# Routed rows of a mixture of experts in pairs of 64-row halves, one expert a half

### What is the reference?

```python
route_prob = softmax(xt @ Ws + bs)
p, routes = max(route_prob), argmax(route_prob)
h = gelu(einsum('td,edf->tef', xt, W1) + b1)      # 192 -> 768, nine experts
out = einsum('tef,efd->ted', h, W2) + b2          # 768 -> 192
common, sel = out[:, 0], out[t, routes[t]]
final = where(routes == 0, common * (p / p), p * sel + (1 - p) * common)
```

### What does the change do?

The packed array is cut into halves of 64 rows, each expert beginning at a multiple of 64: at most 43 halves, in 22 pairs of 128 rows. The two halves of a pair may have different experts. Up weights of all experts are loaded to SBUF once, after attention, and the weights of each half are copied from there to a fixed place, by VectorE for the first half and ScalarE for the second. Down weights of a pair's second half are fetched from HBM for each pair. Each up matmul of 128 weight columns and 128 tokens becomes four of 64 weight columns and 64 tokens; each down matmul of 128 tokens becomes two of 64. The up bias is added by VectorE, one instruction a half, and the GELU is one instruction a pair. TensorE's register loads of the experts of the next down projections stand behind the first chunk of a unit's last down. Pairs are taken by twos, the last two one by one.

```diff
-GROUPS = (TOKENS + (EXPERTS - 1) * (P - 1)) // P
+HALF = P // 2
+HALVES = (TOKENS + (EXPERTS - 1) * (HALF - 1)) // HALF
+PAIRS = (HALVES + 1) // 2
+GROUPS = 2 * PAIRS
+EXPERT_HALVES = TOKENS // HALF
+UNITS = [(n, n + 1) for n in range(0, PAIRS - 2, 2)] + [(PAIRS - 2,), (PAIRS - 1,)]
...
-        W1R = [cut(WCOLS) for _ in range(RING)]
-        XTF = [cut(2 * P) for _ in range(RING)]
-        XF = [cut(ROW) for _ in range(RING)]
-        YR = [cut(D) for _ in range(RING)]
-        BASE = [cut(D) for _ in range(4)]
+        W1ALL = cut(EXPERTS * WCOLS)
+        W1 = W1ALL[:, 0:WCOLS]
+        HB = [cut(DFF) for _ in range(2)]
+        HT = [sb(f"HT{i}", DFF) for i in range(2)]
         HTR = HT + [cut(DFF) for _ in range(2)]
+        WUP = [XN2T[:, i * WCOLS:(i + 1) * WCOLS] for i in range(4)] + [QK[:, i * WCOLS:(i + 1) * WCOLS] for i in range(4)]
+        WDOWN = [XN2[:, i * W2_COLS:(i + 1) * W2_COLS] for i in range(3)] + [H[:, 0:W2_COLS]]
+        marks[0] = 0
+        def cut_k(n):
+            a = 2 * TOKENS + marks[0]
+            marks[0] += n
+            assert marks[0] <= 2 * TOKENS, marks
+            return QK[:, a:a + n]
+        XTF = [cut_k(2 * P) for _ in range(RING)]
+        XF = [cut_k(ROW) for _ in range(RING)]
+        YR = [cut_k(D) for _ in range(RING)]
+        BASE = [cut_k(D) for _ in range(4)]
...
+        def up_weights(n, h):
+            return WUP[n % RING * 2 + h]
+        def halves_of(n):
+            return range(2 if 2 * n + 1 < HALVES else 1)
+        def halves_before(n):
+            return min(2 * n, HALVES)
...
-            def load_group_up(n):
-                if n >= RING:
-                    sp.wait_ge(f1_done, 2 * (TILES + n - RING + 1))
-                expert = sp.value_load(GROUP_EXPERT[0:1, n:n + 1], min_val=0, max_val=EXPERTS - 1)
-                load_up(W1R[n % RING], expert, w1_in[n % RING])
-            sp.wait_ge(groups_ready, 1)
-            for n in range(2):
-                load_group_up(n)
+            def load_down_weights(n):
+                if 2 * n + 1 < HALVES:
+                    if n >= RING:
+                        sp.wait_ge(y_done, TILES + 2 * (n - RING + 1))
+                    elif n == RING - 1:
+                        sp.wait_ge(base_ready, TILES)
+                    expert = sp.value_load(GROUP_EXPERT[0:1, 2 * n + 1:2 * n + 2], min_val=0, max_val=EXPERTS - 1)
+                    sp.dma_start(WDOWN[n % RING], w2[:, bass.ds(expert * W2_COLS, W2_COLS)]).then_inc(down_w_in[n % RING], 16)
+            sp.wait_ge(pv_done, FOURS)
+            sp.wait_ge(h_plus_xn, TILES)
+            for r in range(2):
+                sp.wait_ge(v_stored[r], 16 * (TILES // 2))
+            for e in range(1, EXPERTS):
+                load_up(e, e + 1, up_w_in)
             for t in range(BASES_FIRST):
                 store_base(t)
-            for n in range(2, RING):
-                load_group_up(n)
             sp.wait_ge(scattered, 16 * TILES)
             for n in range(2):
                 load_group(n)
             sp.dma_start(SLOT_ROWS[:, :].rearrange("p (g w) -> p g w", w=2),
                          packed.rearrange("(g p) w -> p g w", p=P)[:, :, D:ROW]).then_inc(slot_rows_in, 16)
+            sp.wait_ge(groups_ready, 1)
             for n in range(2, RING):
                 load_group(n)
+            for n in range(2):
+                load_down_weights(n)
             for t in range(BASES_FIRST, TILES):
                 store_base(t)
-            for n0 in range(RING, GROUPS, 2):
-                pair = range(n0, min(n0 + 2, GROUPS))
-                for n in pair:
-                    load_group(n)
-                for n in pair:
-                    load_group_up(n)
+            for n in range(2, PAIRS):
+                if n + 2 < PAIRS and n + 2 >= RING:
+                    load_group(n + 2)
+                load_down_weights(n)
...
-            def group_up(ns):
-                for n in ns:
-                    pe.wait_ge(w1_in[n % RING], 48 * (n // RING + 1))
-                    pe.wait_ge(ffn_xt, n + 1)
-                    if n == 1:
-                        pe.wait_ge(y_used, TILES)
-                    up_wide(TILES + n, XTF[n % RING], W1R[n % RING], group_banks(n), TILES + n - 2 if n != 1 else None)
-                for n in ns:
-                    up_rest(XTF[n % RING], W1R[n % RING], group_banks(n))
-            def group_down(n):
-                expert = pe.value_load(GROUP_EXPERT[0:1, n:n + 1], min_val=0, max_val=EXPERTS - 1)
+            def group_wide(n):
+                pe.wait_ge(ffn_xt, n + 1)
+                if n == 0:
+                    pe.wait_ge(gelu_done, 2 * TILES)
+                elif n == 1:
+                    pe.wait_ge(y_used, TILES)
+                else:
+                    pe.wait_ge(half_biased, halves_before(n - 1))
+                banks, x = group_banks(n), XTF[n % RING]
+                for h in halves_of(n):
+                    pe.wait_ge(up_w_copied[h], n + 1)
+                    for c in range(FC):
+                        g, at = c // (FC // 2), c % (FC // 2) * P
+                        for b in range(2):
+                            pe.matmul(half(banks, g)[b * HALF:(b + 1) * HALF, at + h * HALF:at + (h + 1) * HALF],
+                                      up_weights(n, h)[:, c * P + b * HALF:c * P + (b + 1) * HALF], x[:, h * HALF:(h + 1) * HALF],
+                                      start=h == 0 and at == 0, stop=False, skip_group_check=True)
+            def group_narrow(n):
+                banks, x = group_banks(n), XTF[n % RING]
+                for h in halves_of(n):
+                    for c in range(FC // 2):
+                        at = c * P
+                        for b in range(2):
+                            for g in range(2):
+                                rows = slice(g * DB, g * DB + DB)
+                                last = pe.matmul(half(banks, g)[b * HALF:(b + 1) * HALF, at + h * HALF:at + (h + 1) * HALF],
+                                                 up_weights(n, h)[rows, DFF + at + b * HALF:DFF + at + (b + 1) * HALF],
+                                                 x[rows, P + h * HALF:P + (h + 1) * HALF],
+                                                 start=False, stop=True, skip_group_check=True)
+                                if c == FC // 2 - 1 and b == 1:
+                                    last.then_inc(half_up_done, 1)
+            def first_expert(n):
+                return pe.value_load(GROUP_EXPERT[0:1, 2 * n:2 * n + 1], min_val=0, max_val=EXPERTS - 1)
+            def group_down(n, expert, then_load=()):
                 if n >= 2:
-                    pe.wait_ge(y_used, TILES + n - 1)
-                down(TILES + n, HTR[n % RING], expert, qk_bank if n % 2 else conv_bank)
-            for n0 in range(0, GROUPS, 2):
-                pair = range(n0, min(n0 + 2, GROUPS))
-                for n in range(n0 + 2, min(n0 + 4, GROUPS)):
+                    pe.wait_ge(y_used, TILES + halves_before(n - 1))
+                pe.wait_ge(pair_gelu_done, n + 1)
+                if 2 * n + 1 < HALVES:
+                    pe.wait_ge(down_w_in[n % RING], 16 * (n // RING + 1))
+                to = qk_bank if n % 2 else conv_bank
+                loaded = []
+                for c in range(FC):
+                    if c == 1:
+                        loaded = [first_expert(m) for m in then_load]
+                    for h in halves_of(n):
+                        w = WDOWN[n % RING][:, c * D:(c + 1) * D] if h else W2[:, bass.ds((expert * FC + c) * D, D)]
+                        last = pe.matmul(to[h * HALF:(h + 1) * HALF, 0:D], HTR[n % RING][:, c * P + h * HALF:c * P + (h + 1) * HALF],
+                                         w, start=c == 0, stop=c == FC - 1)
+                        if c == FC - 1:
+                            last.then_inc(y_done, 1)
+                return loaded
+            def unit_down(u, experts):
+                loaded = []
+                for n, expert in zip(UNITS[u], experts):
+                    loaded += group_down(n, expert, UNITS[u + 1] if n == UNITS[u][-1] and u + 1 < len(UNITS) else ())
+                return loaded
+            experts = [first_expert(n) for n in UNITS[0]]
+            for u, unit in enumerate(UNITS):
+                for n in UNITS[u + 1] if u + 1 < len(UNITS) else ():
                     transpose_group(n)
-                group_up(pair)
-                if n0 >= 2:
-                    for n in (n0 - 2, n0 - 1):
-                        group_down(n)
-            for n in range(GROUPS - 2 + GROUPS % 2, GROUPS):
-                group_down(n)
+                for n in unit:
+                    group_wide(n)
+                for n in unit:
+                    group_narrow(n)
+                if u >= 1:
+                    experts = unit_down(u - 1, experts)
+            unit_down(len(UNITS) - 1, experts)
...
+            def copy_up_weights(n):
+                if 2 * n + 1 < HALVES:
```

(160 more changed lines are left out.)

4 lines of the change are left out of this document (2 added, 2 removed).

### Where does the old version spend its time?

The page is one execution under the profiler, slowest core; times in us unless marked ns, Lnnn a source line. Parts: engine busy times, 40 slices in busy tenths (PEclk is TensorE's granted clock), DMA queues, the critical chain, the costliest instruction groups (busy, mean ns, idle before and its releaser), DMA issues.

```text
span 368.9 us, 9462 instructions
## 1 busy us (share of the span) xinstructions
PE 348.1 (94%) x3275; PEld 322.1 (87%) x3275; DVE 171.6 (47%) x517; ACT 159.2 (43%) x507; POOL 175.0 (47%) x234
## 2 busy tenths in 40 slices
PE   4889999999999999998889999999999999999992
PEld 4678798899999999988879999999999999999991
DVE  3566778888888864654423475212121111111121
ACT  1122232333333357576634533445754444555430
POOL 1567797977776765343121037700133333333334
PEclk9999999999999999999989999999999999999997
DMA  8825476899655311101000018751877767677310
GB/s 269 280 91 149 137 224 180 262 211 292 176 174 175 135 48 49 36 16 38 0 2 0 3 37 272 227 117 48 231 202 182 171 162 196 156 175 169 77 19 0
DMA packets 39591, 49.70 MB, mean 135 GB/s; under 512 B 9788, under 2 KB 31305, under 8 KB 39545
## 3 DMA queue, kind: packets, MB, share of 16 engines
q1 hardware_dynamic: 34521, 43.39, 40.2%
q0 software_dynamic: 5024, 5.72, 8.4%
HBM read 39.84 MB, written 10.27 MB: 136 GB/s over the span
## 4 chain that ended last, share of the span: by engine, by line
PE 87%; DMA 3%; ACT 3%; DVE 2%; issue 1%; SPq 1%; POOL 1%; POOLq 1%; DVEq 0%
PE up_banks L592 12%; PE conv_bank L479 9%; PE up_banks L600 7%; PE score_banks L609 7%; PE conv_bank L609 7%; PE score_banks L542 7%; PE qk_bank L609 6%; PE score_banks L592 4%; PE vo_bank L558 4%; PE turn_bank L484 2%; DMA ARENA<-in_patches 2%; PE score_banks L600 2%; PE turn_bank L502 2%; PE qk_bank L520 2%; PE qk_bank L521 2%; PE conv_bank L570 1%
## 5 line engine op out<-in xcount | busy, mean ns | idle before, releaser
L1241 POOL DMA_INDIRECT out<-ARENA,SLOT_ROWS x25 | 38.6, 1546 | 85.8 <-DVE ARENA L1140 54.2
L479 PE MATMUL conv_bank<-ARENA 128*128 128x192 f32 x216 | 40.9, 341 | 8.0 <-DMA ARENA<-in_conv_w 5.3
L784 ACT ACTIVATE HT<-up_banks,B1T 128x128 f32<-128x128 f32 x108 | 29.8, 375 | 39.5 <-PE up_banks L600 39.5
L479 PEld LDWEIGHTS conv_bank<-ARENA 128*128 128x128 f32 x216 | 36.4, 198 | 9.5 <-DMA ARENA<-in_conv_w 5.3
L1193 POOL TENSOR_TENSOR ARENA<-ARENA,R 108x768 f32<-108x768 f32 x16 | 23.9, 1495 | 38.5 <-DVE R L915 38.4
L1138 DVE TENSOR_TENSOR ARENA<-conv_bank,B 128x192 f32<-128x192 f32 x13 | 4.6, 358 | 68.8 <-PE conv_bank L609 68.8
L592 PE MATMUL up_banks<-XN2T,W 128*128 128x128 f32 x216 | 28.3, 283 | 3.0 <-DVE QK L961 3.0
L592 PEld LDWEIGHTS up_banks<-XN2T,W 128*128 128x128 f32 x216 | 27.0, 197 | 3.9 <-DVE QK L961 3.9
L609 PE MATMUL score_banks<-W,HT 128*128 128x192 f32 x156 | 28.6, 333 | 0.3 <-issue 0.3
L1181 POOL TENSOR_TENSOR ARENA<-QK,GM 128x432 f32<-128x432 f32 x32 | 28.8, 921 | 0.0
L1231 POOL DMA_INDIRECT packed_tokens<-XN,SLOT x18 | 17.8, 991 | 22.0 <-DVE SLOT L1044 16.8
(11 more groups left out here) (168 smaller groups left out, 783.3 us busy)
## 6 DMA issues: line engine op xcount, KB each, us to landing
ARENA<-in_w SPq DMA_DIRECT2D x25, 384.0 KB, 3.2
ARENA<-in_patches SPq DMA_DIRECT2D x18, 384.0 KB, 3.3
ARENA<-v_rows SPq DMA_DIRECT2D x48, 108.0 KB
W<-in_w SPq DMA_DIRECT2D x9, 576.0 KB, 6.1
ARENA<-in_w_rest SPq DMA_DIRECT2D x50, 96.0 KB, 3.7
packed_tokens<-ZERO POOLq DMA_DIRECT2D x1, 2425.0 KB, 16.3
ARENA<-packed_tokens SPq DMA_DIRECT2D x25, 97.0 KB, 3.5
v_rows<-ARENA SPq DMA_DIRECT2D x18, 96.0 KB, 2.1
```

Of the source, the lines that this page charges most:

```text
L479: last = pe.matmul(conv_bank[:, 0:D], PT[t % 2][:, c * P:c * P + P], CW[:, c * D:c * D + D], start=c == 0, stop=c == KC - 1)
L784: last = act.activation(h[:, to:to + P], half(banks, g)[:, c * P:c * P + P], ACT.Gelu, bias=b1[:, bias:bias + 1])
L1241: pool.indirect_dma_start(out, bass.IndirectOffsetOnAxis(ap=SLOT_ROWS[:, 2 * n + 1:2 * n + 2].bitcast(I32), axis=0), YR[n % RING], None, b ...
```

### How fast was the old version?

| | before |
|---|---|
| median of 3 runs | 371.99 us (369.39 to 372.47) |
| the profiled execution, its own time | 370.74 us |
| its span in the profile | 368.9 us |
| mean granted TensorE clock | 0.99 |
| TensorE busy (PE) | 348.1 us, 94% |
| weight loads (PEld, overlap PE) | 322.1 us, 87% |
| VectorE (DVE) | 171.6 us, 47% |
| ScalarE (ACT) | 159.2 us, 43% |
| GpSimd (POOL) | 175.0 us, 47% |
| share of TensorE in the chain that ended last | 87% |

### What did the forecast say?

TensorE was taken to bound the routed stage: 25 groups of 4.37 us (109 us) become 21.5 pairs of 4.37 + 1.0 - 0.15 = 5.2 us (112 us), VectorE 118 us; some 6 us growth gives 378 us, range 360 to 389.

### What happened to the run time?

Slower: a run takes 6.6% more time than it did.

| | before | after |
|---|---|---|
| median | 372.22 us (4 runs, 369.39 to 372.47) | 397.82 us (4 runs, 392.96 to 399.34) |
| ratio after / before | | 1.0656 (95%: 1.0598 to 1.0715) |
| the profiled execution, its own time | 370.74 us | 399.34 us |
| its span | 368.9 us | 397.5 us |
| mean granted TensorE clock | 0.99 | 0.951 |

The change makes the kernel 6.6% slower. The four executions after took 392.96, 396.44, 399.20 and 399.34 us; the profiled one is the longest, and the ratio leaves out the two longest, which count as slow.

The account below looks back on a forecast made before the run.

Parts of the forecast that it names:

- both reasons for it: Routed stage: slower up matmuls on TensorE (5.2 us a pair, 112 us) and VectorE as second limit (5.5 us, 118 us).
- The DMA volume hardly changes: Routed stage: the bytes moved stay about the same, so transfers got no time in the sum.
- The pace of small matmuls: Routed up projection on TensorE: 96 matmuls a pair at 36 ns, 3.5 us in place of 2.46 us.
- the other side: Routed stage: four small tiles run side by side, up part keeps 2.46 us, kernel 354 us; faster by over 1%: 0.28.
- VectorE as a second limit: Routed stage: five register reads (2.2 us) plus copy, biases and passes (3.3 us), about 5.5 us a pair, 118 us.
- Downs and the hidden expert read: Routed down projections on TensorE: unchanged at 12 x 184 = 2.2 us a pair, less about 0.15 us for the hidden read.

### Why was the prediction wrong?

The prediction said slower, 378 us with a range of 360 to 389, and the kernel took 397.8. The direction was right by luck: both reasons for it were wrong, the cause that made the kernel slow was not in the sum, and with no transfer late the change makes it 1% faster.

**The main cause: rows queued behind down weights.** SyncE issues its DMAs in program order. In the changed kernel the read of every second pair's rows stands behind a fetch of 576 KB of down weights, and that fetch waits until an earlier pair's down projection is done. So the read went out about 1 us before TensorE wanted the rows, landed 3.8 us after its issue, and TensorE stood still for 2.3 to 2.7 us in seven of eight units, 18.2 us in all. In six of them the granted clock then fell from 1.00 to 0.50, and a wide part of 1.45 us took up to 2.8; that cost 8.6 us more. With nothing changed but that read put ahead of the fetch, the kernel took 371.8 us in place of 397.8, and a unit of two pairs 9.6 us in place of 13.3. With the order kept and the fetches cut to a sixth, the rows landed after 2.1 us, the waits fell to 6.7 us, and the kernel took 370.2 us in its one run, a wait of 4.4 us at the start of the routed stage being gone as well: both the late issue and the bytes ahead matter.

The Trainium skill, "DMA: Bandwidth & Descriptors", section "Queues, rings and completion order", says that SyncE's DMAs share one ring on each DMA engine and are consumed in ring order. The fall of the landing from 3.8 to 2.1 us, with less ahead in the same queue, agrees, though it does not tell the order of the queue from a bandwidth that is shared.

**The step that failed: "The DMA volume hardly changes".** With this sentence the prediction put the transfers at nothing in its sum. It was true (49.70 MB before, 51.69 after) and beside the point. The prediction asked how many bytes move, not in which order they are issued and what each issue waits for. Before, the up weights were fetched behind the reads of both groups; after, a fetch with a wait of its own stood between the reads of two pairs.

**The pace of small matmuls: put too slow, by 1.1 us a pair.** The prediction charged 36 ns for each of 96 up matmuls of 64 columns, 3.5 us a pair, from attention matmuls with 64 weight columns. In an undisturbed unit 48 wide ones took 1.45 us (30 ns) and 48 narrow ones 0.75 (16 ns): 2.2 us, about what 24 large ones took before (1.34 + 0.77 = 2.1 us from start to start). That fits four 64 by 64 tiles of the array working side by side, which the prediction held only as the way to the other side. With no transfer late, the whole up part took 2.4 us a pair, 0.2 more than a group's before, where 1.0 more had been charged. A pair came to 4.7 us and not the 5.2 of the sum, which makes 11 us over 21.5 pairs; the other side's 4.2 us was too low. The Trainium skill, "TensorE: Matmul & The Clock Gate", section "Measured speedup vs the span model", reports speedups for tiles packed by rows and columns together, 6.32 times for nine tiles of 32 by 32. That 16 ns for a narrow one, over four quarters of the array, stand against 30 ns for a wide one, over two halves, agrees in kind; no run here shows that figure.

**VectorE as a second limit: wrong.** It was put at 5.5 us a pair. In a unit with nothing to wait for, its passes sum to 1.52 + 4 x 0.56 + 4 x 0.355 + 2 x 0.32 = 5.8 us, with about 2.5 us at issue: 4.2 us a pair, below TensorE's 4.7; with no transfer late, TensorE was busy for 20.00 of 20 us and VectorE for 12.44. Of the forecast, 2.2 us were five register reads a pair, which showed as 1.2 us at issue, and 3.3 us were passes, which took 2.9.

**Downs and the hidden expert read: right in the main.** A pair's 24 down instructions take 2.0 us from start to start, as many columns as a group's 12 before in 2.06 us; the two halves run side by side. With the expert read back at the head of each down the repaired order took 374.4 us against 371.8, 0.12 us a down where 0.15 was forecast (0.24 by the ratios to the kernel before, 1.0140 and 1.0001).

**The start was not priced.** The first routed matmul came 6.15 us later, 4.4 us of it in a wait for up weights that VectorE copies only after its base rows, whose stores lay behind the first 1.2 MB of down weights. Clearing that too, by putting stores and row reads ahead of these fetches, gave 368.35 us, a ratio of 0.9902 (0.9854 to 0.9949) to the kernel before.

So the change had a gain in it. Three groups fewer are worth 13 us, but a pair costs about 4.7 us where a group cost 4.37, so that the routed stage falls from 109.2 to 104.7 us when no transfer is late. The order of one queue turned that into a loss of 25.6 us (397.82 - 372.22, the medians). In the profiled executions the routed stage took 131.6 us with the late rows and 104.7 us without; 18.2 us of waits and 8.6 us of half clock come to about the whole of these 26.9 us. The 8.6 us are read from the trace, and no run gained them: with useless transposes in the waits the clock stayed at 1.00 and the wide parts kept to 2.95 us a unit, but the kernel took 400.1 us, as the fills also stood where no wait had been and other gaps opened.

### What carries over to other kernels?

When a change puts a transfer that waits for a buffer into a queue, look at what stands behind it in that queue: it inherits the wait and the bytes. Order the issues by when they are wanted, and read ahead of fetches whose buffers come free late. The landing time of a transfer (3.8 us or 4.8) matters less than how long before its use it is issued (1 us or 9).

### What was not expected of the hardware?

Float32 matmuls of 64 by 64 weights took 16 ns apiece when they alternated over the four quarters of the array, against 30 ns with 128 rows and 64 columns, while attention matmuls with 64 weight columns and 36 moving columns had shown 36 ns.

Six stretches of 2.4 to 2.7 us without matmuls were each followed by a granted clock of 0.50 in the rows behind them; behind one of 2.3 us, and behind the waits of about 1 us with the fetches cut to a sixth, the rows showed 1.00. Transposes of the identity in the same stretches kept it at 1.00.
